# Maxima, norms and audio reordered in the attention phases of a decoder kernel

### Which function is being tuned?

```
x = x + L0_attn(layernorm(x))            # q, k rotated: q*cos + rotate_half(q)*sin
x = x + experts(layernorm(x), ids, ctx)
x = x + bit_mlp(layernorm(x))
x = x + L1_attn(layernorm(x))
x = x + L1_xattn(layernorm(x), ctx, mask)
x = x + fp8_linear(x)

attn:  probs = softmax(q @ k.T * scale);  out = (probs @ v) @ out_w.T + out_b
xattn: probs = softmax(clip(where(mask, clip(q @ k.T / sqrt(32)), -10000)))
       delta = rs * ((probs @ v) @ Wo.T + bo)
       delta = (delta - mean) / sqrt(var + eps) * gamma + beta
```

### What was edited?

- Self attention: the projections alternate K and Q by chunk, so a group's K and Q are ready after every second projection. The plan is written anew: pairs come two at a time with the later projections, one or two with a V tile, and are spread over the heads at four places of a unit instead of three, of which one lies between the two halves of the scores.
- Rotary: the product with the sine is written back to its PSUM bank instead of to SBUF, and the bank is free only after the sum. GpSimd waits for the scatter of a batch in the next batch, behind that batch's projections, instead of at the batch's end.
- Cross attention: GpSimd makes the low halves of the next batch's first four projections between the norms of the batch before, and the next norm after the other four. The audio's scaled high half is made by ScalarE in four chunks over four units, and its low half by VectorE ahead of the output projection's evictions, instead of by GpSimd within the heads.

```diff
     def proj_of(self, n):
-        w = n // 2 % 2
-        return (1 - w if self.cross else w), 2 * (n // 4) + n % 2
+        if self.cross:
+            return 1 - n // 2 % 2, 2 * (n // 4) + n % 2
+        return n % 2, n // 2
...
-    LEAD_PROJ = (0, 0, 0, 0, 2, 2, 2, 2)
-    LEAD_V = (2, 2, 2, 2)
-    IN_UNIT = {0: (1, 0, 1), 1: (1, "max", 1), 2: (1, 0, 1), 3: (1, 0, 1), 4: (1, 0, "max"), 5: (0, 0, 1),
-               6: (1, 0, 1), 7: (1, 0, 1), 8: (1, 0, 0), 9: (0, 0, 1), 10: ("max", 0, 0), 13: (0, 0, "x"), 15: (0, 0, "x")}
-    LEAD_PROJ_ROPE = (0, 0, 0, 0, 0, 1, 1, 1)
-    LEAD_V_ROPE = (2, 3, 3, 3)
-    IN_UNIT_ROPE = {0: (1, 0, 1), 1: (1, "max", 1), 2: (1, 0, 1), 3: (1, 0, 1), 4: (1, 0, 0), 5: (0, 0, 1),
-                    6: (1, "max", 1), 7: (1, 0, 1), 8: (1, 0, 0), 9: (1, 0, 1), 10: (1, 0, "max"), 13: (0, 0, "x"), 15: (0, 0, "x")}
+    WITH_PROJ = ("", "", "pp", "pp", "pp", "pp", "pp", "pp")
+    WITH_V = ("mpp", "p", "p", "p")
+    WITH_UNIT = {0: ",p,,p", 1: "m,,p,", 2: ",p,,p", 3: ",,p,", 4: ",p,,p", 5: "m,,p,", 6: ",p,,p", 7: ",,p,", 8: ",p,,p",
+                 9: ",,p,", 10: ",m,,", 13: ",,,x", 15: ",,,x"}
+    ROPE_WITH_PROJ = ("", "", "", "", "pp", "pp", "pp", "pp")
+    ROPE_WITH_V = ("mpp", "pp", "pp", "pp")
+    ROPE_WITH_UNIT = {0: ",p,,p", 1: "m,,p,", 2: ",p,,p", 3: ",,p,", 4: ",p,,p", 5: ",,p,m", 6: ",p,,p", 7: ",,p,", 8: ",p,,p",
+                      9: ",,p,", 10: ",p,,m", 13: ",,,x", 15: ",,,x"}
...
             for h in range(2):
+                if h:
+                    self.pe_planned(pe, b, u, 1)
...
-            self.pe_planned(pe, b, u, 1)
+            self.pe_planned(pe, b, u, 2)
             if u:
                 self.pe_values(pe, u - 1, b, ones=False)
-            self.pe_planned(pe, b, u, 2)
+            self.pe_planned(pe, b, u, 3)
...
-    def act_audio(self, act, n):
-        raw = self.m.raw[:, 0]
+    def act_audio(self, act, n, c):
         act.wait_ge(*self.at(self.audio_loaded, n * 16 + 16))
-        act.activation(raw, raw, ACT.Copy, scale=WSCALE).then_inc(self.audio_scaled, 1)
-        act.wait_ge(*self.at(self.audio_scaled, n + 1))
-        act.activation(self.cth[:, 0], raw, ACT.Copy).then_inc(self.audio_high, 1)
+        act.activation(self.cth[:, 0, c], self.m.raw[:, 0, c], ACT.Copy, scale=WSCALE).then_inc(self.audio_high, 1)
+
+    def dve_audio(self, v, n):
+        v.wait_ge(*self.at(self.audio_high, n * C + C))
+        v.scalar_tensor_tensor(out=flat(self.cth[:, 1]), in0=flat(self.m.raw[:, 0]), scalar=WSCALE, in1=flat(self.cth[:, 0]),
+                               op0=ALU.mult, op1=ALU.subtract).then_inc(self.audio_low, 1)
...
-                if self.cross and u == NH // 2:
-                    self.act_audio(act, b + 1)
+                if self.cross and NH // 2 <= u < NH // 2 + C:
+                    self.act_audio(act, b + 1, u - NH // 2)
...
         if self.cross:
+            self.dve_audio(v, 0)
             v.wait_ge(*self.at(self.const, n))
...
             self.dve_heads(v, b)
+            if self.cross:
+                self.dve_audio(v, b + 1)
...
-        v.tensor_tensor(self.t2, self.bank(item), self.sin, ALU.mult).then_inc(self.bank_free[self.place[item][0]], 1)
-        self.wait_read(v, item, b)
+        v.tensor_tensor(self.bank(item), self.bank(item), self.sin, ALU.mult).then_inc(self.sin_part, 1)
+        v.wait_ge(*self.at(self.sin_part, b * self.NPROJ + n + 1))
         v.wait_ge(*self.at(self.t1_ready, b * self.NPROJ + n + 1))
         v.wait_ge(*self.at(self.fl, b * self.NPROJ + max(n - 1, 0)))
-        v.tensor_tensor(self.qr[:, n % 2, :], self.t1[:, n % 2, :], self.t2, ALU.add).then_inc(self.rotated, 1)
+        v.tensor_tensor(self.qr[:, n % 2, :], self.bank(item), self.t1[:, n % 2, :], ALU.add).then_inc(self.rotated, 1)
...
+    def pool_self(self, g, b, first):
+        m = self.m
+        for n in range(self.NPROJ):
+            if self.rope:
+                self.wait_read(g, ("proj", n), b)
+                g.wait_ge(*self.at(self.rotated, b * self.NPROJ + max(n - 1, 0)))
+                g.tensor_tensor(self.t1[:, n % 2, :], self.qb[:, n % 2, :], self.cos, ALU.mult).then_inc(self.t1_ready, 1)
+                if n:
+                    self.pool_low(g, n - 1, b)
+            else:
+                self.pool_low(g, n, b)
+        if self.rope:
+            self.pool_low(g, self.NPROJ - 1, b)
+            if not first:
+                g.wait_ge(self.scattered, b * (16 * T))
+            g.sem_inc(self.xn_sent, 1)
+            g.wait_ge(*m.x_all)
+        self.pool_bias(g, self.ob, b)
...
+    def pool_cross(self, g):
+
+        half = self.NPROJ // 2
+        for n in range(half):
+            self.pool_low(g, n, 0)
+
+        def batch(b, last):
+            for n in range(half, self.NPROJ):
+                self.pool_low(g, n, b)
+            self.norm.pool(g, b)
+            self.pool_bias(g, self.beta, b)
             for c in range(C - 1):
                 self.pool_context(g, c, b)
+            if not last:
+                self.pool_low(g, 0, b + 1)
+            self.dnorm.pool(g, b)
+            if not last:
+                for n in range(1, half):
+                    self.pool_low(g, n, b + 1)
+            self.ynorm.pool(g, b)
+        with g.Fori(0, NB - 1) as b:
+            batch(b, False)
+        batch(NB - 1, True)
...
-    def pool_audio(self, g, n):
-        g.wait_ge(*self.at(self.audio_high, n + 1))
-        g.tensor_tensor(flat(self.cth[:, 1]), flat(self.m.raw[:, 0]), flat(self.cth[:, 0]), ALU.subtract).then_inc(self.audio_low, 1)
```

More of the change, by code:

```diff
@@ L433, in __init__ @@
             self.t1 = take(2 * S).rearrange("p (n t) -> p n t", n=2)
-            self.t2 = take(S)
             self.qr = take(2 * S).rearrange("p (n t) -> p n t", n=2)
@@ L448, in __init__ @@
             self.mask, self.hi = take(NB * T, I32), take(NB * T)
-            self.audio_loaded, self.audio_high, self.audio_low = s("audio_loaded", 16 * (NB + 1)), s("audio_high", NB + 1), s("audio_low", NB + 1)
-            self.audio_scaled = s("audio_scaled", NB + 1)
+            self.audio_loaded, self.audio_high, self.audio_low = s("audio_loaded", 16 * (NB + 1)), s("audio_high", C * (NB + 1)), s("audio_low", NB + 1)
             self.clipped = self.sems("clipped", 2, NB * NH)
@@ L476, in __init__ @@
         assert len(seq) % 4 == 0 and self.place["v", 0][0] == 0
-        u = NB * self.uses
-        self.bank_full, self.bank_free = self.sems("bank_full", 4, u), self.sems("bank_free", 4, u)
+        self.ahead = {it: seq[n - 4] for n, it in enumerate(seq) if n >= 4}
+        self.frees, self.freed = [0] * 4, {}
+        for n, it in enumerate(seq):
+            self.freed[it] = self.frees[n % 4]
+            self.frees[n % 4] += it[0] != "rot"
+        self.bank_full = self.sems("bank_full", 4, NB * self.uses)
+        self.bank_free = [self.sem(f"bank_free{k}", NB * self.frees[k]) for k in range(4)]
         self.plan = self.make_plan()
@@ L486, in __init__ @@
         self.mdma = s("max_stacked", 0 if cross else NB * C * 16)
+        self.sin_part = s("sin_part", rope * NB * self.NPROJ)
         self.t1_ready, self.rotated = s("cos_part", rope * NB * self.NPROJ), s("rotated", rope * NB * self.NPROJ)
@@ L498, in wait_free @@
     def wait_free(self, eng, item, b):
-        k, u = self.place[item]
-        eng.wait_ge(*self.at(self.bank_free[k], b * self.uses + u))
+        k, before = self.place[item][0], self.ahead.get(item, (None,))
+        if before[0] == "rot":
+            eng.wait_ge(*self.at(self.rotated, b * self.NPROJ + before[1] + 1))
+        else:
+            eng.wait_ge(*self.at(self.bank_free[k], b * self.frees[k] + self.freed[item]))
     def wait_full(self, eng, item, b):
@@ L506, in wait_read @@
     def wait_read(self, eng, item, b):
-        k, u = self.place[item]
-        eng.wait_ge(*self.at(self.bank_free[k], b * self.uses + u + 1))
+        k = self.place[item][0]
+        eng.wait_ge(*self.at(self.bank_free[k], b * self.frees[k] + self.freed[item] + 1))
     def bank(self, item):
@@ L527 @@
-    LEAD_PROJ_ROPE = (0, 0, 0, 0, 0, 1, 1, 1)
-    LEAD_V_ROPE = (2, 3, 3, 3)
-    IN_UNIT_ROPE = {0: (1, 0, 1), 1: (1, "max", 1), 2: (1, 0, 1), 3: (1, 0, 1), 4: (1, 0, 0), 5: (0, 0, 1),
-                    6: (1, "max", 1), 7: (1, 0, 1), 8: (1, 0, 0), 9: (1, 0, 1), 10: (1, 0, "max"), 13: (0, 0, "x"), 15: (0, 0, "x")}
-    IN_UNIT_CROSS = {12: (0, 0, "x"), 14: (0, 0, "x")}
-    def make_plan(self):
-        lead_proj, lead_v, units = ((), (), self.IN_UNIT_CROSS) if self.cross else (
-            (self.LEAD_PROJ_ROPE, self.LEAD_V_ROPE, self.IN_UNIT_ROPE) if self.rope else (self.LEAD_PROJ, self.LEAD_V, self.IN_UNIT))
-        plan, self.slots = {}, {}
[L540 to L564, removed]
@@ new lines @@
+    CROSS_WITH_UNIT = {12: ",,,x", 14: ",,,x"}
+    def make_plan(self):
+        if self.cross:
+            proj, values, units = (), (), self.CROSS_WITH_UNIT
+        elif self.rope:
```

(97 more changed lines are left out.)

### What does the profiler show before the change?

How to read it: one execution, slowest core, us unless ns; L and a number is a source line. 1 busy time by engine, 2 the same in 40 slices (tenths; PEclk the granted TensorE clock), 3 DMA queues, 4 the chain that set the end, 5 groups by cost and what they waited for, 6 DMA issues and landing times.

```text
span 2050.1 us, 28139 instructions
## 1 busy us (share of the span) xinstructions
PE 1618.0 (79%) x9252; PEld 619.2 (30%) x9253; DVE 1215.5 (59%) x1762; ACT 841.2 (41%) x981; POOL 508.8 (25%) x413
## 2 busy tenths in 40 slices
PE   2888898898866991677678989898868889787837
PEld 1323223223125660334332323232222323223213
DVE  3764655646553553999665463637435646556668
ACT  1253252241442331677545344353446263453622
POOL 1503314116021004411131302122141222323215
PEclk9999899898888996889889999999979899899968
DMA  3600201102022435200030101102231020202102
GB/s 131 212 7 22 60 0 50 32 0 67 16 82 94 143 133 125 35 0 0 4 98 13 45 17 26 35 8 54 91 90 32 14 61 20 61 20 49 33 6 82
DMA packets 80842, 106.08 MB, mean 52 GB/s; under 512 B 14112, under 2 KB 51360, under 8 KB 80672
## 3 DMA queue, kind: packets, MB, share of 16 engines
q1 hardware_dynamic: 77216, 97.14, 16.0%
q0 software_dynamic: 3584, 8.39, 2.0%
HBM read 49.26 MB, written 18.35 MB: 33 GB/s over the span
## 4 chain that ended last, share of the span: by engine, by line
PE 46%; issue 24%; DVE 18%; POOL 5%; ACT 3%; DMA 2%; SPq 1%; DVEq 0%; POOLq 0%; ACTq 0%
PE ps L398 21%; PE ps L710 10%; DVE arena L901 6%; PE ps L794 5%; PE ps L660 3%; PE ps L1453 2%; ACT arena L880 1%; DVE xn L186 1%; DVE arena L1064 1%; PE ps L731 1%; PE ps L682 1%; DVE arena L1566 1%; DVE arena L935 1%; POOL rstd L199 1%; PE ps L1715 1%
## 5 line engine op out<-in xcount | busy, mean ns | idle before, releaser
L880 ACT ACTIVATE arena<-ps 128x1024 f32<-128x1024 f32 x384 | 371.8, 1023 | 432.4 <-PE ps L794 432.3
L710 PE MATMUL ps<-arena 128*32 128x512 f32 x3072 | 412.0, 637 | 40.3 <-DVE arena L935 33.1
L901 DVE TENSOR_REDUCE arena<-ps 128x2 f32<-128x1024 f32 x256 | 307.2, 1221 | 155.2 <-PE ps L660 155.2
L398 PE MATMUL ps<-xt,w 128*128 128x512 f16 (+1 forms) x1872 | 298.8, 313 | 30.0 <-DVE arena L968 18.1
L794 PE MATMUL ps<-arena 97*128 97x512 f16 (+1 forms) x768 | 214.8, 402 | 15.4 <-ACT arena L880 12.8
L398 PEld LDWEIGHTS ps<-xt,w 128*128 128x128 f16 (+1 forms) x1872 | 156.8, 100 | 168.9 <-issue 63.5
L398 PE MATMUL ps<-w,arena 128*128 128x512 f16 (+1 forms) x804 | 178.7, 379 | 12.7 <-issue 12.7
L1064 DVE TENSOR_SCALAR arena<-arena 128x1024 f32<-128x1024 f32 x128 | 118.1, 930 | 87.2 <-ACT arena L880 86.5
L865 ACT ACTIVATE arena<-ps,arena 128x512 f32<-128x512 f32 x96 | 65.7, 685 | 252.6 <-PE ps L398 144.2
L1081 POOL TENSOR_TENSOR arena<-arena 128x512 f32<-128x512 f32 x36 | 48.4, 1345 | 465.4 <-DVE arena L940 465.4
L1140 POOL TENSOR_TENSOR arena<-arena 128x512 f16<-128x512 f32 x96 | 111.2, 1159 | 146.8 <-ACT arena L869 120.0
(11 more groups left out here) (170 smaller groups left out, 1979.1 us busy)
## 6 DMA issues: line engine op xcount, KB each, us to landing
arena<-arena SPq DMA_DIRECT2D x576, 64.0 KB, 2.0
raw<-in_ctxT SPq DMA_DIRECT2D x8, 1024.0 KB, 5.4
raw<-in_ffn_parts SPq DMA_DIRECT2D x16, 512.0 KB, 3.6
sorted_x<-arena SPq DMA_DIRECT2D x1, 4864.0 KB, 26.0
arena<-sorted_x SPq DMA_DIRECT2D x19, 256.0 KB, 3.6
sorted_y<-arena SPq DMA_DIRECT2D x19, 256.0 KB, 2.1
out<-x SPq DMA_DIRECT2D x16, 256.0 KB, 2.1
x<-in_x SPq DMA_DIRECT2D x1, 3072.0 KB, 14.1
```

What stands on the lines that cost most here:

```text
L398: last = pe.matmul(out, left[l](cl[k]), right[r](cr[k]), start=start and k == 0 and a == 0, stop=stop and k == n - 1 and a == 2)
L710: last = pe.matmul(self.m.ps[HD * j:HD * (j + 1), 7 if ones else 6, :], left, self.pt[:, u % 2, j * S:(j + 1) * S], start=kb == 0, stop=kb ...
L880: act.activation(self.pt[:, u % 2, 2 * h * S:(2 * h + 2) * S], flat(self.m.ps[:, 2 * h:2 * h + 2, :]), ACT.Exp, scale=SOFTMAX_SCALE).then_ ...
L901: v.tensor_reduce(self.mx[:, g % 2, j:j + 2, t:t + 1].rearrange("p h t -> p (h t)"), self.slot_banks(item, b), AX.X, ALU.max).then_inc(sel ...
```

### What were the times without the change?

| what | value |
|---|---|
| median of 3 runs | 2047.62 us (2046.94 to 2048.89) |
| the profiled execution's own time | 2051.91 us |
| span of its profile | 2050.1 us |
| mean granted TensorE clock | 0.898 of full speed |
| TensorE matmul (PE) | 1618.0 us busy, 79% |
| VectorE (DVE) | 1215.5 us, 59% |
| ScalarE (ACT) | 841.2 us, 41% |
| GpSimd (POOL) | 508.8 us, 25% |
| the chain of waits, by engine | PE 46%, issue 24%, DVE 18%, POOL 5%, ACT 3%, DMA 2% |

### What happened to the run time?

Faster: a run takes 5.2% less time than it did.

The changed kernel takes 1937.86 us (median of 4 runs, 1936.43 to 1941.08), the kernel before, with one more run in that comparison, 2047.28 us: 109 us off. The ratio over all these runs is 0.9483, with a 95% interval from 0.9437 to 0.9530; it is a little higher than that of the two medians (0.9466), as the added run of the kernel before took only 2032.10 us.

A forecast was written before the change was run, and what follows sets the result against it. The prediction took TensorE as the bound, losing time to waits and the lower clock after them. Terms 35 + 13 - 2 + 46 + 16 + 8 = 116 us were cut to 105 us off: 1943 us, range 1905 to 1990 us.

The forecast's parts named there:

- the gain from cross attention's norms: Cross attention between batches: low halves put between the norms let projections run through, 9.6 + 2.0 us at three boundaries, 35 us.
- that from the audio: Cross attention: the audio's subtraction leaves GpSimd, so two VectorE clippings are no longer slowed; about 3 us in four batches, 13 us.
- The maxima's term: Self attention, both layers: earlier, spread maxima save two thirds of TensorE's 69.8 us idle for their reductions, 46 us.
- The clock: Rope batches: projection matmuls, at half the earlier rate after waits for the maxima, speed up; about 4 us each, 16 us.
- the way to lose: Rope layer: maxima delay VectorE's rotation, which holds its PSUM bank longer; every projection waits, gains cancel: 2060 us; slower 0.05.
- The scatter wait: Rope boundary: the 5.26 us wait shrinks as GpSimd no longer sits out the scatter; about 2.5 us at three boundaries, 8 us.
- The start of cross attention: At the phase's start VectorE gains an audio operation ahead of its constants: 2 us lost.

### Why the prediction held

The forecast was 1943 us, and 1937.86 us was measured. The direction was right, and the waits that the prediction named were those that shrank. That the total came out within 5 us is luck in part: the gain from cross attention's norms was put about 16 us too high and that from the audio about 14 us too low, and the two errors cancelled.

- **The main cause.** The gain of 109 us has no single source, but the largest is the new order and plan of the maxima in the self attentions: with the old order and plan alone put back, the kernel took 1975.78 us, 38 us more. TensorE's waits for the reductions of the maxima fell from 69.8 us in the kernel before to 30.7 us in the changed kernel and came to 66.7 us (50.9 and 15.8 us at the pairs and the turned maxima) with the old plan:

```profile
  PE ps L663: 50.9, 77
  PE ps L674: 15.8, 16
```

Between the first scores of the batches, where the parts can be told apart, the rotary attention gained 51.3 us: 23.8 us come back with the old plan, 11.9 us with the sine product in SBUF, 10.8 us with the old scatter wait. Cross attention gained 39.1 us: 18.5 us come back with GpSimd's low halves behind the norm again, 19.0 us with the old audio.

- **The maxima's term.** The prediction took two thirds of the 69.8 us of waits, 46 us, and 16 us for the lower clock behind them, 62 us in all. The waits fell by 39 us. With the old plan alone put back the kernel took 38 us more, with the sine product in SBUF as well 52 us more (1990.30 us): the term was too large for the plan, and part of it belongs to the sine product, which the prediction did not count as a gain.

- **The clock: a step that missed.** The prediction counted on matmuls running faster once the waits for the maxima are gone. The clock did rise: in the rotary stretch from the first projection to the first scores the granted clock went from 0.86 to 0.96, and blocks of 12 V matmuls that had taken up to 5.30 us (close to the 1.2 GHz level) take 2.75 us (2.4 GHz). Over the whole span TensorE is busy 45.5 us less for the same matmuls. The stretch in the kernel before and in the changed kernel (start and end, length, busy times of the engines, then the granted clock, DMA share and GB/s):

```profile
320.00:382.10 62.10, 49.95 (x192) 19.15 (x191) 40.41 (x51) 9.97 (x16) 31.86 (x27) 0.86 0.25 67
```

```profile
291.70:340.10 48.40, 43.86 (x195) 17.79 (x194) 35.24 (x51) 9.97 (x16) 29.20 (x27) 0.96 0.26 71
```

But the waits for the maxima alone don't bring the low clock: with the old plan alone put back they were there again, 66.7 us, and the clock in this stretch stayed at 0.96. With the sine product in SBUF alone it was 0.94, and with both put back 0.91, with V blocks of 4.45 and 4.06 us. What lifts it from 0.86 to 0.91 was not tried apart.

- **The sine product in PSUM.** The prediction named it as the way to lose: the PSUM bank is held longer. That loss is not seen: with the product in SBUF, and the bank free after it, TensorE's wait before the third rotation is 2.59 us, in the changed kernel 2.73 us. And a benefit was missed. VectorE's sum of the two rotated parts took 1.38 us (median) when both its inputs lay in SBUF and GpSimd was working beside it, and takes 0.69 us with one input in PSUM; GpSimd's cosine product fell from 1.71 to 1.27 us with it. With the product in SBUF again the rotary batches took 4.0 us more. The Trainium skill, "SBUF — State Buffer", section "Who interferes with whom", states that a VectorE instruction with two SBUF inputs contends with a GpSimd instruction that reads SBUF; by that rule the sum is free of contention once an input is in PSUM, and the trace agrees (0.691 us median, 0.693 us at most).

- **The scatter wait.** Forecast at 2.5 us a boundary, 8 us in all. With the wait put back at the batch's end, the three rotary intervals took 10.8 us more and the kernel 1949.31 us. The wait of TensorE before the third rotation was 4.95 us in that kernel and is 2.73 us in the changed one (5.26 us in the kernel before). The excess is slower matmuls behind the longer wait: the rotation took 2.07 us instead of 1.12 us, the next 12 matmuls 4.79 us instead of 4.44 us.

- **Cross attention's norms: the step that missed.** The prediction gave the whole stall of 9.6 us and the 2 us of slow matmuls behind it back, 35 us at three boundaries. With all low halves behind the norm again, GpSimd's old order, the kernel took 1951.59 us and three cross intervals grew by 18.5 us only. What was overlooked is that GpSimd's low halves, once they are early, run beside VectorE's norms, and these become slower. In the kernel before:

```profile
1732.60 2.77 DVE L1031 SCALAR_TENSOR_TENSOR arena<-arena,mv 128x512 f32<-128x512 f32 x4
1735.58 2.74 DVE L1038 SCALAR_TENSOR_TENSOR x<-arena,rstd,x 128x512 f32 x4 [0.21 <-DVE arena L1031]
...
1742.65 1.91 DVE L186 TENSOR_SCALAR xn<-x,mv,rstd 128x512 f32 x4 [1.40 <-POOL rstd L199]
```

The same three operations in the changed kernel:

```profile
1645.79 3.64 DVE L1042 SCALAR_TENSOR_TENSOR arena<-arena,mv 128x512 f32<-128x512 f32 x4
...
1649.94 4.27 DVE L1049 SCALAR_TENSOR_TENSOR x<-arena,rstd,x 128x512 f32 x4 [0.51 <-POOL rstd L199]
...
1658.53 3.58 DVE L186 TENSOR_SCALAR xn<-x,mv,rstd 128x512 f32 x4 [1.40 <-POOL rstd L199]
```

From the first statistics to the last result the norms between two batches took 27.6 us in the kernel before, 33.2 us in the changed kernel, and 27.6 us again with GpSimd's old order. V's evictions stand behind them, and TensorE waits 4.26 us for these before the first scores. The 5.6 us that the norms lost are more than this wait.

- **The audio: the step that was too small.** The prediction counted only the slowed clippings, 3 us in each of four batches, 13 us (with the mean of 0.93 us for an undisturbed clipping, which includes the slow ones; the median is 0.75 us). With the old audio put back, the kernel took 1960.27 us; three cross intervals took 19.0 us more and the time from the last batch's first scores to the end 7.6 us, 26.6 us in all. Left out were ScalarE's two whole operations (1.90 and 1.91 us) between exponentials, for which TensorE waited 2.28 us, and the slow matmuls behind this wait and behind the one for the slowed clippings, 3.5 and 3.6 us for 16 instead of 1.9 us.

- **The start of cross attention.** A loss of 2 us was forecast for VectorE's audio operation ahead of the constants, and it is there: TensorE's wait for the constants ahead of the first projection went from 18.14 to 20.35 us, and was 18.50 us with the old audio put back.

What stays open: how the plan's 38 us split among the alternation of K and Q, the earlier start and the even spacing in the heads. The traces say only that in the rotary batch 5.9 us of the 7.4 us lie ahead of the heads (54.2 us with the old plan, 48.3 us in the changed kernel) and 1.3 us in them.

### What carries over to other kernels?

When a stall of the bounding engine is taken away by moving another engine's work, look at what that work will run beside, and at who is next in line: here 9.5 us of stall gave about 6 us a boundary, because the moved work slowed VectorE, for which TensorE then waited. Long operations of another engine between short, critical ones cost nearly their own length here, 6 to 8 us a batch for 7.9 us of audio operations on ScalarE and GpSimd, through the waits and the slower matmuls behind them. In pieces between the short ones on ScalarE, and on VectorE at a time when it is idle, the same work cost almost nothing: in the changed kernel TensorE's matmuls of the scores wait 0.5 us for exponentials in the whole run, with the old audio 11.3 us. And where VectorE works beside GpSimd, an input left in PSUM can halve an instruction.

### What did the runs show of the hardware?

Not every wait of TensorE was followed by slow matmuls: behind 2.73 us, 12 matmuls took 4.44 us, behind another of 1.80 us they took 2.76 us, in the same batch. The length of the wait alone does not decide it: with the sine product in SBUF, the same wait of 1.80 us was followed by 12 matmuls in 4.45 us.

The untouched last phase differs by 5 us between the profiles of these kernels. Four integer operations of VectorE there took 4.64 us in the changed kernel and 1.42 us with the low halves behind the norm, while GpSimd added a bias in both; the timelines of VectorE, first of the changed kernel:

```profile
1910.89 4.64 DVE L1789 TENSOR_SCALAR arena<-arena 128x512 int32<-128x512 int32 x4
```

```profile
1931.45 1.42 DVE L1778 TENSOR_SCALAR arena<-arena 128x512 int32<-128x512 int32 x4
```

In the changed kernel GpSimd's last eight additions took 18.48 us, in the other 25.07 us: which of the two engines is slowed there differs from kernel to kernel, though this phase's code is the same. A difference of 5 us between two medians is thus no proof of a cause, where the intervals of the phase itself don't show it.
